# Folding product groups from stage 8 with whole-round transfers, and two batch units moved to early stages

## What was changed

Fold rounds begin at stage 8 instead of 9, and quad (6, 7) is no longer kept whole at stage 9. A fold round whose first block lies before stage 10 is folded by one transfer of 1 MB; later ones keep their two transfers of 512 KB. Quad (6, 7) is summed in batch units from stage 12 on instead of 10; in place of those two units, quad (4, 5) gets units with stages 0 and 1, which run in stages 5 and 6, and the pairs blocks that held these pairs in stages 4 and 5 fall away. The rule that keeps the number of single blocks a multiple of four now holds from stage 7 on. The plan's constants follow.

```diff
--- before.py
+++ after.py
@@ -38,7 +38,7 @@
 BLOCK_US, SUM_US, SWITCH_US, PRODUCT_US, SIGNAL_US = 0.86, 0.86, 0.17, 1.15, 0.2
 FIRST_WARM, HALF_WARM = 20, 12
 REDUCE_US, BANK_US = 3.85, 0.7
-FOLD_US, FOLDED_US, FOLD_LATE_US = 1.25, 6.5, 1.5
+FOLD_US, FOLDED_US, FOLD_LATE_US = 1.25, (8.0, 6.5), 1.5
 BURST_BLOCKS = 4
 NEVER = 1e9
 
@@ -46,9 +46,12 @@
 
 QUADS = [(J, J + 1) for J in range(0, NJ, 2)]
 ROW_QUADS = [(4, 5), (6, 7)]
-BATCH_FROM = {(4, 5): 6, (6, 7): 10}
-FOLD_FROM = 9
-WHOLE = [((6, 7), 9)]
+BATCH_FROM = {(4, 5): 6, (6, 7): 12}
+
+UNITS_BACK = {5: [((4, 5), 0)], 6: [((4, 5), 1)]}
+FOLD_FROM = 8
+HALVES_FROM = 10
+WHOLE = []
 
 RESTS = {b[1]: (a, b) for a, b in zip(QUADS[::2], QUADS[1::2])}
 FOLD_QUADS = [q for q in QUADS if q not in ROW_QUADS and q != QUADS[-1]] + [(6, 7)]
@@ -92,6 +95,11 @@
     return next(q for q in QUADS if m in q)
 
 
+def stage_of(block):
+
+    return max(block.J, quad_of(block.m)[1]) if block.kind == "batch" else block.J
+
+
 def blocks():
 
 
@@ -99,19 +107,22 @@
     out, late, early = [], [], 0
     for J in range(NJ):
         units, groups, single = [], [], []
+        for q, m in UNITS_BACK.get(J, []):
+            units.append([Block("batch", q[0], m, half) for half in range(2)])
+        back = [m for some in UNITS_BACK.values() for q, m in some if J in q]
         for q in QUADS:
             if q[1] < J:
                 whole = J < FOLD_FROM or (q, J) in WHOLE
                 kind = "batch" if BATCH_FROM.get(q, NJ) <= J else "pairs" if whole else "fold"
                 if kind == "pairs":
-                    single += [[Block(kind, m, J)] for m in q]
+                    single += [[Block(kind, m, J)] for m in q if m not in back]
                 else:
                     (units if kind == "batch" else groups).append([Block(kind, q[0], J, half) for half in range(2)])
             elif q[0] < J:
                 single.append([Block("next" if q[1] == J else "pairs", q[0], J)])
         if J in RESTS:
             single.append([Block("rest", J, J)])
-        if J >= FOLD_FROM:
+        if J >= FOLD_FROM - 1:
             late += single
             count = (early + len(late)) // 4 * 4 - early
             single, late = late[:count], late[count:]
@@ -186,6 +197,11 @@
     return out
 
 
+def fold_parts(r):
+
+    return 2 if blocks()[r.blocks[0]].J >= HALVES_FROM else 1
+
+
 def last_of_bank(g):
     return g + 1 == len(rounds()) or rounds()[g + 1].bank != rounds()[g].bank
 
@@ -294,8 +310,9 @@
         (g, part), begin = folds.pop(0)
         pool = max(pool, begin) + FOLD_US
         pool_steps.append(("fold", (g, part)))
-        if part:
-            ready[g] = folded[g] = pool + FOLDED_US
+        parts = fold_parts(all_rounds[g])
+        if part == parts - 1:
+            ready[g] = folded[g] = pool + FOLDED_US[parts - 1]
 
     def pool_until(until):
         while True:
@@ -370,13 +387,13 @@
     for J in HOT_STAGES:
         turn()
     for n in range(len(block)):
-        while block[n].J not in turned:
+        while stage_of(block[n]) not in turned:
             while todo[0] not in landed:
                 lookup()
             while len(pending) > 1 and max(pe, can_begin(pending[0])) + SUM_US <= landed[todo[0]]:
                 add_sum()
             turn()
-            if block[n].J in turned:
+            if stage_of(block[n]) in turned:
                 add_sums(max(0, len(pending) - 1), 1)
         free = slot_free(n)
         if block[n].kind == "batch":
@@ -384,7 +401,7 @@
                 act_until(0, batches - XP)
                 free = done[batches - XP]
         steps.append(("block", n))
-        pe = max(pe, turned[block[n].J], product.get(n - NU, 0)) + BLOCK_US
+        pe = max(pe, turned[stage_of(block[n])], product.get(n - NU, 0)) + BLOCK_US
         dve = max(dve, pe, free) + PRODUCT_US
         product[n] = dve + SIGNAL_US
         if block[n].kind == "batch":
@@ -392,8 +409,10 @@
             batches += 1
         else:
             g = round_at[n]
-            if all_rounds[g].folded and block[n].half:
-                folds.append(((g, all_rounds[g].blocks.index(n) // 2), product[n] + FOLD_LATE_US))
+            if all_rounds[g].folded:
+                part, left = divmod(all_rounds[g].blocks.index(n) + 1, 4 // fold_parts(all_rounds[g]))
+                if not left:
+                    folds.append(((g, part - 1), product[n] + FOLD_LATE_US))
             if n == all_rounds[g].blocks[-1]:
                 fresh.append(g)
                 if not all_rounds[g].folded:
@@ -567,7 +586,7 @@
                 if what == "sum":
                     eng.wait_ge(summed, g + 1)
                 else:
-                    eng.wait_ge(folded[g], 2 * 16)
+                    eng.wait_ge(folded[g], fold_parts(all_rounds[g]) * 16)
 
         def wait_front(eng, i):
 
@@ -683,9 +702,11 @@
                 elif what == "fold":
                     g, part = n
                     r = all_rounds[g]
-                    pool.wait_ge(prod_ready, r.blocks[2 * part + 1] + 1)
-                    pool.dma_start(prod[:, r.slot % SLOTS, 2 * part:2 * part + 2, :],
-                                   prod[:, r.other % SLOTS, 2 * part:2 * part + 2, :],
+                    parts = fold_parts(r)
+                    size = STRIPS // parts
+                    some = slice(part * size, (part + 1) * size)
+                    pool.wait_ge(prod_ready, r.blocks[4 // parts * (part + 1) - 1] + 1)
+                    pool.dma_start(prod[:, r.slot % SLOTS, some, :], prod[:, r.other % SLOTS, some, :],
                                    accum_op=ALU.add).then_inc(folded[g], 16)
 
         @block_ctx.scalar
@@ -909,7 +930,7 @@
                     if n == 0:
                         pe.wait_ge(x_ready, len(HOT_STAGES))
                     if r.folded:
-                        pe.wait_ge(folded[n], 2 * 16)
+                        pe.wait_ge(folded[n], fold_parts(r) * 16)
                     else:
                         pe.wait_ge(prod_ready, r.blocks[-1] + 1)
                     if first and r.bank >= 1:
```

## What the kernel has to compute

```python
e = jnp.stack([tbl_0[ids[:, 0]], ..., tbl_31[ids[:, 31]]], axis=1)        # 512 x 32 x 64
row_idx, col_idx = np.triu_indices(32, k=1)
p, q = e[:, row_idx, :], e[:, col_idx, :]
z = jnp.einsum('bpe,fpe,bpf->bp', p, kernel, q)                          # 512 x 496
h = jnp.concatenate([z, dense_ctx], axis=1)                              # 512 x 512
h = jnp.maximum(h @ W_top1 + b_top1, 0.0)
h = jnp.maximum(h @ W_top2 + b_top2, 0.0)
y = h @ W_top3
```

## The kernel as it stood

| stretch | TensorE | VectorE | ScalarE | GpSimd | DMA share |
|---|---|---|---|---|---|
| 0:20 | 18.29 | 11.24 | 8.36 | 13.54 | 0.59 |
| 20:40 | 19.27 | 13.54 | 4.35 | 15.37 | 0.57 |
| 40:60 | 20.00 | 14.82 | 5.76 | 15.12 | 0.33 |
| 60:80 | 20.00 | 18.59 | 18.45 | 15.12 | 0.56 |
| 80:100 | 19.82 | 18.80 | 18.15 | 15.88 | 0.79 |
| 100:120 | 20.00 | 19.98 | 19.51 | 15.53 | 1.05 |
| 120:140 | 19.70 | 17.61 | 19.20 | 15.22 | 1.05 |
| 140:160 | 19.78 | 19.43 | 19.38 | 6.27 | 1.01 |
| 160:180 | 19.88 | 19.99 | 20.00 | 5.94 | 0.87 |
| 180:200 | 20.00 | 6.43 | 8.13 | 0.85 | 0.23 |
| 200:213 | 10.19 | 0.00 | 4.39 | 0.00 | 0.00 |

### One profiled run, no edit

One profiled execution on the slowest core, in us unless ns is written; L12 is line 12 of the kernel. 1 busy time (PEld: TensorE's weight loads), 2 busy tenths in 40 slices (PEclk: granted clock), 3 DMA queues, 4 the chain that ended last, 5 costly groups with the idle time before them and its releaser, 6 DMA issues.

```text
span 213.1 us, 4278 instructions
## 1 busy us (share of the span) xinstructions
PE 206.9 (97%) x1264; PEld 88.5 (42%) x1264; DVE 160.4 (75%) x164; ACT 145.7 (68%) x1057; POOL 118.8 (56%) x126
## 2 busy tenths in 40 slices
PE   7999998999999999999999999999999999999994
PEld 2355543333453535454453444444344333333441
DVE  0697548688888998989999987999899999801000
ACT  0555412101599796999999989999899999921313
POOL 4777877777777777887777787773113231100000
PEclk9999999999999999999999999999999999999999
DMA  5555956145128458399999999999996989600000
GB/s 159 175 168 170 299 119 178 28 94 159 32 42 264 124 134 261 73 193 282 243 272 295 248 285 229 217 233 215 225 200 136 185 173 201 126 0 0 0 0 0
DMA packets 14655, 34.28 MB, mean 161 GB/s; under 512 B 4141, under 2 KB 4401, under 8 KB 14505
## 3 DMA queue, kind: packets, MB, share of 16 engines
q0 software_dynamic: 6816, 16.79, 39.6%
q1 hardware_dynamic: 6152, 15.05, 22.8%
q10 hardware_dynamic: 1664, 2.18, 3.3%
HBM read 16.18 MB, written 0.00 MB: 76 GB/s over the span
## 4 chain that ended last, share of the span: by engine, by line
PE 68%; issue 11%; DVE 9%; DMA 5%; POOL 3%; ACT 2%; ACTq 1%; DVEq 0%
PE u_ps L888 21%; PE z_ps L920 11%; PE u_ps L596 7%; PE u_ps L872 6%; DVE prod L810 5%; DMA gathered<-in_tbl,ids_sb 5%; PE u_ps L843 5%; DVE early L810 3%; PE t_ps L852 3%; PE u_ps L883 3%; PE u_ps L933 2%; PE t_ps L819 2%; PE z_ps L843 2%; PE u_ps L835 2%; PE u_ps L878 2%
## 5 line engine op out<-in xcount | busy, mean ns | idle before, releaser
L739 ACT ACTIVATE early<-early 128x64 f32<-128x64 f32 x512 | 122.4, 246 | 3.8 <-DVE early L810 3.8
L739 ACT ACTIVATION_READ_ACCUMULATOR early<-early 128x1 f32 x512 | 98.2, 192 | 0.0
L889 PE MATMUL u_ps<-factor,k_sb 64*128 64x512 f32 x160 | 79.1, 612 | 0.0
L888 PE MATMUL u_ps<-factor,k_sb 64*128 64x512 f32 x160 | 78.7, 610 | 0.4 <-DVE early L810 0.4
L679 POOL DMA_INDIRECT gathered<-in_tbl,ids_sb x64 | 62.1, 970 | 19.5 <-issue 19.5
L810 DVE TENSOR_TENSOR prod<-u_ps,split 128x1024 f32<-128x1024 f32 x52 | 60.5, 1217 | 3.6 <-PE u_ps L889 2.9
L810 DVE TENSOR_TENSOR prod<-u_ps,factor 128x1024 f32<-128x1024 f32 x40 | 46.4, 1218 | 6.0 <-PE u_ps L889 6.0
L888 PEld LDWEIGHTS u_ps<-factor,k_sb 64*128 64x128 f32 x160 | 26.8, 186 | 44.6 <-issue 42.4
L687 POOL DMA_DIRECT2D prod<-prod x26 | 24.1, 927 | 31.9 <-DVE prod L810 31.4
L679 POOL DMA_INDIRECT quads<-in_tbl,ids_sb x32 | 32.7, 1023 | 12.1 <-issue 9.4
L810 DVE TENSOR_TENSOR early<-u_ps,quads 128x1024 f32<-128x1024 f32 x32 | 37.6, 1217 | 2.2 <-PE u_ps L872 2.2
(11 more groups left out here) (52 smaller groups left out, 133.8 us busy)
## 6 DMA issues: line engine op xcount, KB each, us to landing
prod<-prod POOLq DMA_DIRECT2D x26, 512.0 KB, 5.9
k_sb<-in_kern SPq DMA_DIRECT2D x9, 768.0 KB, 5.7
split<-factor SPq DMA_DIRECT2D x48, 64.0 KB
prod<-in_tbl ACTq DMA_DIRECT2D x8, 224.0 KB
early<-in_hot_ids SPq DMA_DIRECT2D x4, 256.0 KB, 4.4
swapped<-factor SPq DMA_DIRECT2D x8, 128.0 KB, 5.2
gathered<-in_tbl,ids_sb POOLq DMA_INDIRECT x64
w_sb<-in_w SPq DMA_DIRECT2D x1, 1024.0 KB
```

The lines of the kernel that those rows point to most:

```text
L739: last = act.activation(one, one, ACT.Copy, accum_out=batch_z[:, 2 * (w % 2) + t, z:z + 1])
L888: pe.matmul(u[:, 0, :], k[0:E, :], factor[0:E, J, :], start=True, stop=True)
L889: last = pe.matmul(u[:, 1, :], k[E:P, :], factor[E:P, J, :], start=True, stop=True)
```

## Expected

The prediction took TensorE alone to bound the kernel up to about 75 us, then VectorE's products. It summed 215.2 - 3.6 (gain by stage 10) + 1.3 (taken back) = 212.9 us, range 209.8 to 216.2.

## On the chip

Change in run time: +3.4%.

The changed kernel took 222.97 us (median of 4 runs, 221.46 to 223.94), the kernel before 215.28 us beside it (median of 4 runs). The ratio is 1.034, with a 95% interval of 1.031 to 1.038. Executions fall into a faster and a slower state, and each ratio compares the faster ones alone, while each median is over all of them. The forecast was 212.9 us, so the sign is wrong, and the time lies above the range.

What follows compares the result with a forecast made beforehand.

Steps and rivals of the forecast that it cites:

- three rounds fewer: TensorE's sums: rounds fall from 33 to 30 at 1.02 us each, so TensorE loses 3.1 us of work.
- 3.6 us gained by stage 10: Chain of waits up to stage 10: about 2 us from early rounds plus 1.6 us from stages 8 and 9.
- the 2 us put on the two early rounds: Stages 4 and 5, where TensorE sets the pace: two rounds of pairs fewer gain about 2 us.
- The 1.6 us put on the two rounds of stages 8 and 9: Stages 8 and 9: two rounds of pairs fewer, with VectorE capping the gain near 0.8 us a round.
- three more fold issues on GpSimd, 3.8 us: Up to stage 11: 11 folds instead of 8, each 0.97 us plus 0.30 us gap, before stage 13's lookups.
- took back 1.3 us: Lookups of stage 13: TensorE comes earlier and the data later, so about 1.3 us of the gain is lost.
- The prediction's own rival: Landings of stages 12 to 14 slip 3.8 us plus 3 us queueing; gain gone, about 3 us wait exposed, 218 us.
- one more folded round: Stages 10 and 11 gain one folded round, which holds four blocks and costs 4.4 us on TensorE.

## Afterwards

### Why the prediction was wrong

**Main cause.** A fold is a transfer that adds one half of the products onto the other, and a turn is the step in which TensorE transposes the looked-up rows of a stage. Folding from stage 8 puts three folds of 1 MB into a DMA queue that also carries the lookups, and the moved units add a folded round at stages 10 and 11. With the order unchanged and a quarter of the bytes in every fold (three quarters of the additions are left out), the time fell from 222.97 to 213.3 us, and TensorE waited for no transfer after 40 us. With only the three 1 MB folds cut to a quarter it fell to 215.86 us. So the bytes of the folds in a full queue are the cause, and 7.1 of the 9.7 us hang on these three transfers (3.2 of 4.4% by the ratios to the kernel before).

**How the loss is made up.** The profiled spans are 219.7 us for the changed kernel and 214.0 us with the three folds small. The starts of the same steps give the shares. The turn of stage 11 starts 99.45 - 96.79 = 2.7 us later in the changed kernel, after a wait of 3.0 us (TensorE had got there some 0.4 us sooner, a lead it already had at its first turn). It waits because its last lookup, issued right behind the third fold, took 10.97 us to land. The next sum starts 104.09 - 100.05 = 4.0 us later, because the 16 matmuls between them ran at the lower clock, 3.40 us instead of 2.00 us. The wait for a fold near 130 us starts and ends in step, 130.80 - 126.74 = 4.1 us later. Behind it two sums at half clock took 3.56 us instead of 1.92 us, and from the turn that follows on the distance is 137.94 - 132.23 = 5.7 us, the whole difference of the spans. The second wait itself, 2.9 us, is in both; with every fold small it is gone too, and the span is 211.4 us. The changed kernel's profile is of the fastest of its four executions. Its median is 1.5 us above that one, and no trace shows where; in two of the other three the mean granted clock was 0.975, against 0.984 in the profiled one.

**The gain was over-estimated.** The prediction counted three rounds fewer, and 3.6 us gained by stage 10. The three rounds did fall away (264 sum matmuls to 240), but the turn of stage 10 came at 80.38 us instead of 81.99 us, 1.6 us sooner. By then 80 sum matmuls had run instead of 96, which is two rounds fewer: the 2 us put on the two early rounds are nearly there. The 1.6 us put on the two rounds of stages 8 and 9 are not, and they hardly came later: with a quarter of the bytes in every fold the kernel was only 2 us faster than before. A likely reason is VectorE, which was busy for 114.7 of the 120 us from 60 to 180 us in that run, at 1216 ns a product; this was not tried by itself.

**The step that failed: what the folds take back.** The prediction charged three more fold issues on GpSimd, 3.8 us, put them in front of the lookups of stage 13 and took back 1.3 us. Place, kind and size were wrong. The wait came at stage 11, which before had no fold ahead of its lookups. It came from bytes and not from issue time: the DMA engines were full earlier (DMA share 1.03 from 80 to 100 us, 0.79 before), and with a quarter of the bytes in the three 1 MB folds the wait went, though each of their issues then took 1.40 us or more instead of 0.98 us. A wait of 3.0 us there and 1.4 us for the lower clock behind it, and 1.6 us for the clock behind the next wait, stand in the traces where the prediction had 1.3 us. The evidence was there: in the kernel before, a lookup issued among folds already took 11.01 us to land, with no slack at its turn. With 3 MB more in the same queue a wait of microseconds was to be expected. The prediction's own rival, in which the landings of stages 12 to 14 slip by the 3.8 us of issues and another 3 us of queueing and the kernel ends at 218 us, named the queueing but was still 5 us short.

**Three steps that were missing.** First, folds as well as lookups land later in a full queue. A fold of 512 KB took 14.95 us, and TensorE waited 2.94 us for it at the sum that needs it. The median before the change was 5.9 us, but the two folds issued at 109.3 and 111.6 us already took 12.7 and 13.0 us there, and TensorE did not wait for them. So the landing grew by 2 us at this place, and the rest of the wait comes from when TensorE needs the fold. Second, the lower clock behind each idle stretch: 1.4 us and 1.6 us in the rows; with the idle stretches filled by matmuls on zeros the granted clock was 1.000 and the kernel took 220.90 us, although the second filling ended 1.4 us after the fold had landed. Third, taking two batch units from stages 10 and 11 turns them into fold work. The prediction entered that as one more folded round; alone, with folds from stage 9, the moved units took 218.97 us, 1.7% more than before, with waits of 1.08 and 2.89 us for folds that took 13.1 and 14.9 us to land.

**The two parts do not add up.** Folds from stage 8 alone took 216.53 us (about +1 us by the ratio of 1.0045), the moved units alone 218.97 us (+3.9 us), and both 222.97 us (+7.7 us against 215.28 us). With the early folds alone the third 1 MB fold is issued at 88.11 us, just behind the last lookup of stage 11, and the turn of stage 11 waits for nothing; with both it is issued at 87.06 us, just ahead of it. The DMA share from 80 to 100 us was 1.03 in both, so full DMA engines alone do not make this wait. `plan()` fixes the order ahead of the run; that it put the fold in front because the moved units let TensorE and VectorE run ahead is argued. Only the orders are read from the traces, and that this one place explains the whole excess was not tried.

**Queues share the engines.** The loads of matrices that SyncE issues, on a queue of their own, went from a median of 5.7 us to 8.4 us from issue to landing, and the DMA share was at its full level from 80 us on. With a quarter of the bytes in every fold these loads took 4.9 us. The Trainium skill, "DMA: Bandwidth & Descriptors", section "Issuing engines are not separate DMA queues", says that transfers started by any engine end up on the same 16 DMA engines and interleave. By that rule the folds slow transfers of other queues too, and the trace agrees.

**What stays open.** Raising the plan's landing estimates to 11 and 13 us gave 222.32 us, so that order does not help; others, or holding the third fold behind the last lookup of stage 11 with the rest unchanged, were not tried. The waits for folds may also be tied to the seven product slots, of which a folded round holds two until it has landed; that was argued from the code only, and no trace has VectorE waiting for a fold.

### What to carry to other kernels

When work moves from a compute engine to transfers, price its bytes in the queue at the time when it runs, and look in the trace for how long a small transfer already takes to land there. Here a lookup took 11 us and had no slack, which was the sign that more bytes would be paid for in full. A megabyte in front of a lookup that TensorE needed soon cost more than the sums it saved. Add the clock: the two idle stretches of 3 us cost 1.4 and 1.6 us more behind them.

### What was not expected of the hardware

- The same idle time of TensorE did not always bring the lower clock. After 2.94 us two sums took 3.56 us; after 2.92 us in the kernel with three small folds they took 1.92 us. That was its profiled execution, at a mean granted clock of 0.999; three of its ten executions had 0.991 or 0.992 and took 217.4 to 217.7 us.
- With a quarter of the bytes, a fold's issue on GpSimd took longer (1.40 to 1.46 us for the three folds, 0.98 us whole). The transfers, 256 KB instead of 1 MB, landed after 4.3 us instead of 11.1 us at the median.
